# Two transformer layers on eight cores: a weight's scale taken among the maxima, and banks given back by the instruction that reads them

## What was changed

On VectorE the second weight's maximum and scale move one pair of maxima earlier; the third weight's maximum goes ahead of the last pair of maxima, and its scale ahead of batch 0's outputs. The addition of batch 0's projection and the first quantization of the input come before the small set-up work on masks, ternary weight and activation scale. Five readers give the bank back by the reading instruction itself, and those that waited on the removed semaphores wait on the bank's. TensorE gets 12 more products of `keep_busy`.

```diff
-                if (l, m) == (0, 4):
-                    keep_busy(20, 1)
+                if (l, m) in ((0, 4), (0, 5)):
+                    keep_busy(20 if m == 4 else 12, 1)
...
             def project_t(b):
-                pe.wait_ge(sem(f"o_n_ready0{b}"), T)
+                for t in range(T):
+                    wait_read(pe, f"O0{b}{t}")
...
             def store(t, b):
-                sp.wait_ge(sem(f"res_ready{b}"), t + 1)
+                wait_read(sp, f"LF{t}{b}")
...
                 if b > 0:
-                    act.wait_ge(sem(f"hid_ready{b - 1}"), 2 * t + c + 1)
+                    wait_read(act, f"U{t}{c}{b - 1}")
...
-                    nc.vector.tensor_tensor(o_n[b][:, t, :].rearrange("p (h d) -> p h d", h=H), o[:, :, 0:D],
-                                            rsum[b][:, t, :].unsqueeze(2).to_broadcast([P, H, D]), ALU.mult
-                                            ).then_inc(sem(f"o_n_ready{l}{b}"), 1)
-                    dve.wait_ge(sem(f"o_n_ready{l}{b}"), t + 1)
+                    read(nc.vector.tensor_tensor(o_n[b][:, t, :].rearrange("p (h d) -> p h d", h=H), o[:, :, 0:D],
+                                                 rsum[b][:, t, :].unsqueeze(2).to_broadcast([P, H, D]), ALU.mult), name)
                     if l == 1:
+                        wait_read(dve, name)
                         nc.vector.tensor_tensor(xr[b][:, t, :], xr[b][:, t, :], o_n[b][:, t, :], ALU.add
                                                 ).then_inc(sem(f"x3_ready{b}"), 1)
-                    dve.sem_inc(sem(f"bank_read{at(name) % SHARED}"), 1)
...
-                nc.vector.tensor_tensor(hid[:, t, c * GC:(c + 1) * GC], bank_of(name)[:, 0:GC],
-                                        silu[:, 2 * t + c, :], ALU.mult).then_inc(sem(f"hid_ready{b}"), 1)
-                dve.wait_ge(sem(f"hid_ready{b}"), 2 * t + c + 1)
-                dve.sem_inc(sem(f"bank_read{at(name) % SHARED}"), 1)
+                read(nc.vector.tensor_tensor(hid[:, t, c * GC:(c + 1) * GC], bank_of(name)[:, 0:GC],
+                                             silu[:, 2 * t + c, :], ALU.mult), name)
 
             def quantize_hidden(t, b):
-                dve.wait_ge(sem(f"hid_ready{b}"), 2 * t + 2)
+                for c in range(2):
+                    wait_read(dve, f"U{t}{c}{b}")
...
-                nc.vector.scalar_tensor_tensor(y[b][:, t, :], bank_of(name)[:, 0:C], asc[:, 0:1], xr[b][:, t, :],
-                                               ALU.mult, ALU.add).then_inc(sem(f"res_ready{b}"), 1)
-                dve.wait_ge(sem(f"res_ready{b}"), t + 1)
-                dve.sem_inc(sem(f"bank_read{at(name) % SHARED}"), 1)
+                read(nc.vector.scalar_tensor_tensor(y[b][:, t, :], bank_of(name)[:, 0:C], asc[:, 0:1], xr[b][:, t, :],
+                                                    ALU.mult, ALU.add), name)
...
             parts_lo("k", 1, 1)
+            weight_amax(1, "up")
             maxima(0, 6)
-            weight_amax(1, "up")
-            maxima(0, 7)
             weight_scale(1)
-            maxima(0, 8)
-            maxima(0, 9)
+            for n in range(7, 10):
+                maxima(0, n)
             weight_exponent(1)
             maxima(0, 10)
             weight_step(1)
-            for n in range(11, 16):
+            for n in range(11, 15):
                 maxima(0, n)
             weight_amax(2, "down")
+            maxima(0, 15)
+            weight_scale(2)
             outputs(0, 0)
-            weight_scale(2)
             weight_exponent(2)
             weight_step(2)
+            add_projection(0)
+            quantize_input(0, 0)
             for b in batches:
                 dve.wait_ge(sem(f"loaded_m{b}"), 16)
                 step(nc.vector.tensor_copy(m_f[b][:, :], m_in[b][:, :]))
...
-            add_projection(0)
-            quantize_input(0, 0)
             outputs(0, 1)
             quantize_input(1, 0)
```

## The program it belongs to

```python
def fp4_quant_dequant(x):                     # blocks of 16 along the last dim
    scale = jnp.maximum(jnp.max(jnp.abs(xb), axis=-1, keepdims=True) / 6.0, 1e-12)
    xn = xb / scale
    return _GRID[jnp.searchsorted(_MID, jnp.abs(xn))] * jnp.sign(xn) * scale
...
x = x + attention0(layernorm(x), ctx) @ proj_w + proj_b
h = silu(fp4_linear(n, w_gate)) * fp4_linear(n, w_up)      # n = layernorm(x); inner width 704
x = x + fp4_linear(h, w_down)                              # fp4_linear quantizes both sides
x = x + attention1(layernorm(x), ctx)                      # masked queries
x = x + round_and_clip(layernorm(x) / act_scale) * act_scale @ (ternary - 1).T + bias
```

## Baseline

| | |
|---|---|
| time, median of 3 runs | 185.38 us (185.09 to 185.87) |
| time of the profiled execution | 184.97 us |
| span of its slowest core | 183.2 us |
| TensorE (PE) busy | 152.5 us, 83% |
| VectorE (DVE) busy | 142.0 us, 78% |
| ScalarE (ACT) busy | 73.6 us, 40% |
| GpSimd (POOL) busy | 55.3 us, 30% |
| chain that ended last | DVE 37%, PE 31%, POOL 13%, issue 10% |

### One profiled run, no edit

The page is one execution under the profiler, slowest core; times in us unless marked ns, Lnnn a source line. Parts: engine busy times, 40 slices in busy tenths (PEclk is TensorE's granted clock), DMA queues, the critical chain, the costliest instruction groups (busy, mean ns, idle before and its releaser), DMA issues.

```text
span 183.2 us, 3644 instructions; the slowest of 8 cores (180.6 to 183.2 us)
## 1 busy us (share of the span) xinstructions
PE 152.5 (83%) x1328; PEld 102.4 (56%) x1328; DVE 142.0 (78%) x316; ACT 73.6 (40%) x145; POOL 55.3 (30%) x79
## 2 busy tenths in 40 slices
PE   5989899797898829999979399999889888787923
PEld 5978576564344403676747257768766553343711
DVE  2468896988939467358998898978999988947694
ACT  2031563364559325732322013122141168799300
POOL 8320749069995353594001000010011000001020
PEclk9999999999759995799999969999999999999985
DMA  4794799900000200000000000000820210000101
GB/s 133 165 255 116 137 216 230 203 4 6 2 2 4 73 14 0 4 0 0 4 2 0 0 0 0 0 4 0 114 58 18 53 22 5 4 7 0 58 3 57
DMA packets 14060, 9.03 MB, mean 49 GB/s; under 512 B 3735, under 2 KB 13593, under 8 KB 14042
## 3 DMA queue, kind: packets, MB, share of 16 engines
q1 hardware_dynamic: 10068, 5.25, 13.5%
q10 hardware_dynamic: 3974, 3.54, 8.6%
HBM read 5.05 MB, written 0.52 MB: 30 GB/s over the span
## 4 chain that ended last, share of the span: by engine, by line
DVE 37%; PE 31%; POOL 13%; issue 10%; ACT 4%; SPq 3%; DMA 1%; DVEq 0%; POOLq 0%; ACTq 0%
PE banks L522 6%; PE banks L256 6%; DVE negmax L1201 5%; POOL w_quantized L1058 4%; PE banks L354 4%; POOL wf L1027 4%; DVE f L93 2%; SPq L686 2%; DVE f L97 2%; DVE grid L98 2%; DVE small L90 2%; POOL wf L1045 2%; POOL w_grid L1049 2%; PE banks L275 2%; PE banks L312 2%
## 5 line engine op out<-in xcount | busy, mean ns | idle before, releaser
L1201 DVE TENSOR_REDUCE negmax<-banks 128x2 f32<-128x512 f32 x64 | 40.2, 683 | 5.0 <-PE banks L312 4.9
L850 ACT ACTIVATE probs<-banks 128x512 f32<-128x512 f32 x64 | 34.2, 601 | 17.9 <-PE banks L330 17.5
L522 PE MATMUL banks<-ident 128*128 128x128 f16 x362 | 26.9, 231 | 2.0 <-POOL ident L1066 2.0
L522 PEld LDWEIGHTS banks<-ident 128*128 128x128 f16 x362 | 23.6, 104 | 4.9 <-issue 2.3
L290 PE MATMUL banks<-w_gu,f_qT 128*128 128x352 f32 x64 | 21.7, 494 | 4.1 <-DVEq L1258 3.0
L330 PE MATMUL banks<-q_stack,k_stack 50*128 50x256 f16 x128 | 13.0, 293 | 9.5 <-DVE xr L1241 4.0
L354 PE MATMUL banks<-probs,v_aug 128*32 128x256 f32 x256 | 19.7, 431 | 0.6 <-ACT probs L850 0.6
L290 PEld LDWEIGHTS banks<-w_gu,f_qT 128*128 128x128 f32 x64 | 12.7, 203 | 11.6 <-issue 4.7
L312 PE MATMUL banks<-k_stack,q_stack 48*128 48x256 f16 x128 | 13.0, 281 | 1.1 <-issue 0.4
L1010 POOL TENSOR_TENSOR rstd_Q<-var_eps_Q,minus_half 128x1 f32<-128x1 f32 (+1 forms) x3 | 1.8, 596 | 40.0 <-DVE var_eps_Q L1119 40.0
L330 PEld LDWEIGHTS banks<-q_stack,k_stack 50*128 50x128 f16 x128 | 4.9, 98 | 15.6 <-issue 10.4
(11 more groups left out here) (138 smaller groups left out, 266.0 us busy)
## 6 DMA issues: line engine op xcount, KB each, us to landing
k_stack<-k_parts SPq DMA_DIRECT2D x24, 64.0 KB, 3.5
q_stack<-q_parts SPq DMA_DIRECT2D x11, 64.0 KB, 5.9
nat_gate<-in_L_ffn_w_down ACTq DMA_DIRECT2D x1, 704.0 KB, 10.6
nat_gate<-in_L_ffn_w_gate SPq DMA_DIRECT2D x1, 640.0 KB, 10.1
nat_up<-in_L_ffn_w_up ACTq DMA_DIRECT2D x1, 640.0 KB, 6.4
xr<-in_x SPq DMA_DIRECT2D x2, 256.0 KB, 5.8
out<-y SPq DMA_DIRECT2D x4, 128.0 KB, 1.9
q_stack<-q_parts ACTq DMA_DIRECT2D x7, 64.0 KB, 3.3
```

The costliest lines, as they stand in the source:

```text
L522: nc.tensor.matmul(bank(O_BANK)[:, half * N:half * N + P], ident16[:, :], ident16[:, :], start=True, stop=True)
L850: read(nc.scalar.activation(probs[:, h % 8, :], bank_of(name), ACT.Exp, scale=SCALE), name)
L1201: read(nc.vector.tensor_reduce(negmax[l][b][:, :, j, p], bank_of(name).rearrange("p (t k) -> p t k", t=T), AX_X, ALU.max, negate=True), name)
```

## On the chip

Run time went down by 3.0%.

The changed kernel took 179.99 us (median of 4 runs, 179.08 to 180.59) against 185.24 us for the kernel before (4 runs): the ratio is 0.9704, with a 95% interval of 0.9644 to 0.9764. The profiled execution took 179.85 us; its slowest core is again core 6, with a span of 178.1 us after 183.2.

A forecast was written before the change was run, and what follows sets the result against it. The prediction took VectorE's serial quantization to carry the gain onward from the projection's addition; 3.4 + 1.5 + 1.0 = 5.9 us saved, fillers netting zero, gave 179.5 us, range 177.0 to 182.5.

The forecast's parts named there:

- The hole: Ahead of the addition of batch 0's first-layer projection: with the third inverse scale earlier, the addition starts about 3.4 us earlier.
- The half clock behind the hole: The 5.9 us after TensorE's 4.00 us idle, at granted clock 0.50: up to 2.9 us less, counted as 1.5 us.
- The banks: Hidden products: giving banks back by the reading instruction saves about 0.3 us a pair over four pairs, counted as 1.0 us.
- The fillers: 12 further TensorE products: cost about 0.6 us, may lift the 0.53 clock of 50 to 55 us; nets to zero.
- The path to a slower kernel: Third maximum and fillers delay last maxima and batch 0's outputs some 2 us, hole stays, clock falls: 187.5 us; slower 0.05.

## Review

### Why the prediction was right

The forecast was 179.5 us, faster, and 179.99 us were measured. The main cause of the gain is the one it named: the third weight's scale came so late that GpSimd could not finish its products in time. VectorE stood 3.34 us waiting for them ahead of the projection's addition, and TensorE stood 4.00 us on the slowest core, waiting for the bank (a part of PSUM, which TensorE fills) that the addition gives back. With the scale taken among the maxima, TensorE's wait fell to 0.55 us. With that placement alone undone in the changed kernel, a wait of 2.88 us was back and the kernel took 182.49 us, 2.5 us of the gain. The size was in part luck: of the three terms of the forecast's sum, two were too large, by 1.1 and 0.5 us, and one too small by 0.9. Term by term:

- **The hole, forecast at 3.4 us** (the time from the finished projection to the addition, 68.29 - 64.80 us, which is 3.49). Over the eight cores the addition came 1.35 to 5.19 us earlier, median 3.45; on the slowest 2.89, since there the projection itself was ready only at 65.4 us (64.8 before), held up by a granted clock of 0.50 ahead of it, from 60 to 63 us. The small set-up work that no longer stands between step and addition takes 0.85 us. It counts only on the seven cores where VectorE now waits 0.18 to 0.76 us for the projection, and there less this wait; on the slowest core the wait is 1.72 us.
- **The half clock behind the hole, forecast at 1.5 us.** This is the mis-sized step. It was read from the slowest core and taken for the kernel. Only three of eight cores had that low clock in the profile before, at 0.66 to 0.69 from 67 to 77 us: those with a hole of 4.00 us, where the other five had 1.04 to 2.60. The link between hole and clock held in the other profiles: with the banks alone changed and with the placement undone, the hole was 2.88 to 3.75 us and the clock behind it 0.66 to 0.83 on all 16 cores; wherever the hole was 0.55 us it was 1.00. From the addition to batch 0's second outputs they gained 2.2 to 2.3 us by its going, and lost 1.8 to 1.9 us again at once: with the outputs earlier, VectorE's next quantization ran entirely beside GpSimd's last steps on the third weight. The program holds these steps back until the first quantization is done, so they moved with the addition (75.26 to 72.37 us) and not with the outputs. The quantization took 6.6 us after 4.8 on the slowest core, and 3.3 us when those steps were cut to 16 of 384 columns. What stayed of the clock was about 0.4 us on these cores. On the other five there was no such gain, and the quantization, beside GpSimd before as well, took 0.4 us more.
- **The banks, forecast at 1.0 us.** This term was too small. It counted about 0.3 us for each pair of hidden products (VectorE's gate times up in the feed-forward part). The gaps of 0.21 to 0.31 us after both products of a pair went, with an overlap besides: 0.45, 0.44 and 0.53 us for three pairs on the serial stretch, 1.4 us together. The fourth pair's 0.54 us was lost in a wait of 0.59 us for ScalarE. Batch 0's second outputs, which the sum left out, took 0.47 us less (1.72 us to the next quantization, then 1.25). With the banks' part alone the kernel took 183.60 us against 185.54, a gain of 1.9 us.
- **The fillers, forecast at nothing net.** Without them the changed kernel took 0.9711 of the time before, with them 0.9704. The 12 products took 0.84 us on the slowest core, where 0.6 was forecast. The low clock of 50 to 55 us, which they were to lift, was again a reading of few cores: between 47 and 57 us only cores 6 and 7 were below 1.00 before. Without the fillers the slowest core had a clock of 1.00 there all the same.

For the slowest core that is 2.9 + 0.4 + 1.4 + 0.5 = 5.2 us up to layer 1's first normalization, and its span is 5.1 us shorter. The path to a slower kernel, the last maxima and outputs delayed by the third maximum, did not come about on the slowest core: the outputs began at 58.51 us in place of 59.26, for the maximum stands where VectorE had waited 2.38 us for TensorE. On core 0, whose clock was 0.70 between 50 and 55 us in spite of the fillers, they began 2.3 us later (57.38 us, then 59.70), and yet the addition came 1.35 us earlier, since the scale no longer waits for the outputs.

What stays open: why the granted clock falls ahead of the projection on one core and not on its neighbour. With the new order alone, without the fillers and with the third weight shortened, single cores lost 2.3 to 3.1 us to it: VectorE waited some 3.3 us for the projection where other cores waited 0.18 to 1.06, each time with a clock of 0.66 between 57 and 67 us. No run here isolates what starts it.

### What to carry to other kernels

An idle engine's wait should be followed back through two engines: here the bank that TensorE missed hung on VectorE, which hung on GpSimd, which hung on a few short instructions on VectorE that could run in an earlier idle stretch. A term read from one core's clock should be checked on all cores before it is counted, and so should what the now earlier work will run beside. Let the reading instruction itself give a buffer back: a wait for one's own result only in order to signal left VectorE idle for 0.21 to 0.31 us after each hidden product here.

### What the runs showed of the hardware

VectorE's element-wise steps took the time of GpSimd's steps when the two ran together: 128x256 steps of 0.29 to 0.43 us became 0.81 to 0.98 us, while GpSimd's products took 0.95 us each on average (3.69 us for four); the block maximum kept its 0.41 us. The Trainium skill's page "SBUF — State Buffer", section "Who interferes with whom", says that the two share a pair of ports, held for a whole instruction, which touches steps with two SBUF inputs and fast single-input ones, and not a reduction. The trace agrees in each of the three: 0.42 to 0.88 us for the product of two tiles, 0.29 to 0.98 us for the single-input mask, 0.41 us both times for the reduction. The ports themselves no run here shows.

One core can set the time of eight. In the run with GpSimd's steps shortened, seven cores lay between 172.2 and 176.7 us and the eighth, with 0.66 of the clock for 10 us, at 178.2; the time was that of the full change within the intervals, though the median core was 2.2 us faster. It need not be the core with the lowest mean clock: without the further fillers core 2 set the time at 0.969, and core 3, at 0.956, was 2.2 us faster.
